# First layer of a two-layer transformer: a new order of its loop on all engines, the key copy moved from ScalarE to VectorE, the output chain one step longer

**Trace summary.** The page is one execution under the profiler, slowest core; times in us unless marked ns, Lnnn a source line. Parts: engine busy times, 40 slices in busy tenths (PEclk is TensorE's granted clock), DMA queues, the critical chain, the costliest instruction groups (busy, mean ns, idle before and its releaser), DMA issues.

```text
span 613.1 us, 12797 instructions
## 1 busy us (share of the span) xinstructions
PE 519.3 (85%) x3993; PEld 388.6 (63%) x3993; DVE 397.6 (65%) x1000; ACT 285.5 (47%) x540; POOL 305.3 (50%) x368
## 2 busy tenths in 40 slices
PE   3888888887999999999999999999999994428920
PEld 2455555544446788878887888888887883317920
DVE  3577777775767768776777677867886526682310
ACT  1444444554456665566556655665557421003400
POOL 1433333324158665676558655766577200027754
PEclk9999999996999999999999999999999995558975
DMA  8400000000120000000000000000000004002221
GB/s 305 183 1 0 0 0 0 0 2 1 34 105 2 1 1 2 1 0 0 0 0 0 0 0 0 0 0 0 0 0 0 1 2 143 0 14 48 40 26 17
DMA packets 10920, 14.18 MB, mean 23 GB/s; under 512 B 912, under 2 KB 9488, under 8 KB 10512
## 3 DMA queue, kind: packets, MB, share of 16 engines
q1 hardware_dynamic: 8080, 11.71, 5.5%
q0 software_dynamic: 2816, 2.16, 2.6%
HBM read 10.66 MB, written 3.21 MB: 23 GB/s over the span
## 4 chain that ended last, share of the span: by engine, by line
PE 63%; issue 13%; DVE 11%; POOL 7%; DMA 3%; ACT 2%; DVEq 1%; SPq 0%; POOLq 0%; ACTq 0%
PE PS L307 9%; PE PS L521 9%; PE PS L536 7%; PE PS L546 4%; PE PS L618 3%; PE PS L341 3%; PE PS L550 3%; PE PS L547 3%; DVE mneg L1052 3%; PE PS L330 3%; PE PS L761 3%; PE PS L524 3%; PE PS L773 2%; PE PS L594 2%; PE PS L724 2%
## 5 line engine op out<-in xcount | busy, mean ns | idle before, releaser
L1616 POOL TENSOR_TENSOR rq<-sse,mhalf 128x8 f32<-128x8 f32 x64 | 105.2, 1644 | 7.9 <-POOL sse L1612 5.7
L521 PE MATMUL PS<-QT,KT 64*128 64x128 f32 x512 | 73.9, 285 | 0.0
L521 PEld LDWEIGHTS PS<-QT,KT 64*128 64x128 f32 x512 | 61.7, 187 | 14.6 <-issue 14.4
L1690 POOL TENSOR_TENSOR diag<-identb,mneg 128x512 bf16<-128x512 bf16 x64 | 66.1, 1055 | 3.9 <-DVE mneg L1243 3.9
L879 ACT ACTIVATE qr<-PS 128x512 f32<-128x512 f32 x64 | 38.5, 602 | 60.1 <-DVE qn L1234 43.7
L536 PE MATMUL PS<-Va,EX 128*128 128x65 f32 x512 | 62.5, 270 | 0.0
L536 PEld LDWEIGHTS PS<-Va,EX 128*128 128x128 f32 x512 | 61.2, 192 | 1.1
L1226 DVE TENSOR_REDUCE ss<-sq 128x8 f32<-128x512 f32 x64 | 43.6, 682 | 21.6 <-ACT sq L882 21.6
L910 ACT ACTIVATE EX<-PS 128x512 f32<-128x512 f32 x64 | 38.4, 600 | 40.0 <-PE PS L524 40.0
L1234 DVE TENSOR_TENSOR qn<-qr,rq 128x512 f32<-128x512 f32 x64 | 55.7, 891 | 1.0
L1627 POOL TENSOR_TENSOR Km<-kb,K 128x512 bf16<-128x512 bf16 x16 | 16.8, 1047 | 67.3 <-DVE kb L1046 67.3
(11 more groups left out here) (205 smaller groups left out, 1167.6 us busy)
## 6 DMA issues: line engine op xcount, KB each, us to landing
FC<-in_fc SPq DMA_DIRECT2D x2, 2048.0 KB, 11.8
FC<-in_wqkv SPq DMA_DIRECT2D x1, 1536.0 KB, 8.3
rows<-R SPq DMA_DIRECT2D x1, 1088.0 KB, 6.2
out<-X SPq DMA_DIRECT2D x1, 1024.0 KB, 5.1
X<-in_x SPq DMA_DIRECT2D x1, 896.0 KB, 7.2
W<-in_w SPq DMA_DIRECT2D x2, 256.0 KB, 8.2
Wout<-in_wout SPq DMA_DIRECT2D x1, 512.0 KB, 9.4
B2S<-in_b2s SPq DMA_DIRECT2D x1, 512.0 KB, 10.3
```

Source lines behind the costliest of these rows:

```text
L521: nc.tensor.matmul(PS[:, g % 2, 128 * i:128 * i + 128], KT[rows64(h), h // 2, :], QT[rows64(h), h // 2, :], start=(i == 0), stop=False, sk ...
L1616: Q.tensor_tensor(o, ve, mhalf[:, 0:w], ALU.pow).then_inc(s_out, 1)
L1690: Q.tensor_tensor(diag[:, GH * g:GH * g + GH, :], identb[:, :].unsqueeze(1).to_broadcast([128, GH, 128]), mneg[:, GH * g:GH * g + GH].unsq ...
```

**Old kernel.**

- time, median of 3 runs: 616.02 us (615.49 to 616.23)
- the profiled execution: time, span: 614.87 us, 613.1 us
- granted TensorE clock, mean: 0.934
- TensorE matmul busy: 519.3 us (85%)
- VectorE busy: 397.6 us (65%)
- ScalarE busy: 285.5 us (47%)
- GpSimd busy: 305.3 us (50%)
- `scoresT0` (L330), first and last start: 20.0 and 135.6 us
- `maxima0` (L1052): 32 calls, 39.0 us, mean 1220 ns

**Reference program.**

```python
# layer 0, for x of 16 blocks x 128 tokens x 128 features, 16 heads of 8
h = _layernorm(x) * (1.0 + scale1) + shift1
Q = (h @ Wq + bq).reshape(B, N, NHEAD, HEAD_DIM)
K = (h @ Wk + bk).reshape(B, N, NHEAD, HEAD_DIM)
V = (h @ Wv + bv).reshape(B, N, NHEAD, HEAD_DIM)
scores = jnp.einsum('bqhd,bkhd->bhqk', Q, K) / np.sqrt(HEAD_DIM).astype(np.float32)
attn = jax.nn.softmax(scores, axis=-1)
attn_out = jnp.einsum('bhqk,bkhd->bqhd', attn, V).reshape(B, N, D_MODEL)
attn_out = attn_out @ Wo + bo
x = x + gate1 * attn_out
...
# then a feed-forward part, and layer 1: attention with 16 heads of 64, and 8 experts that
# each take the 256 tokens with the largest gate
```

**Modification.** TensorE's step gets a new order: the projection of the output and the value projection come right behind the transposed scores, the two loop scores are among the first three `values0`, and `values_back` and `turn_o0` come late. `project_o0` is done for block b-2 instead of b-1, and so is VectorE's `gate_o0`. The key's copy goes from ScalarE to VectorE, at the head of the step, and `project_qk0` is split. VectorE takes gate, hidden and add ahead of the maxima, and `scale_o0` behind them. ScalarE takes `bias_o0` last. The step that follows the pipeline is adapted.

```diff
@@ -381,12 +381,14 @@
                     pe.wait_ge(S["a_kT"], n * 1)
                 transposed(PS[:, 6, 0:128], xn[:, :]).then_inc(S["a_xT"], 1)
 
-            def project_qk0(n):
+            def project_k0(n):
                 pe.wait_ge(S["a_hT"], n * 1 + 1)
+                nc.tensor.matmul(PS[:, 6, 128:256], Wqkv0[:, 128:256], hT[:, :], start=True, stop=True)\
+                    .then_inc(S["a_qk"], 1)
+
+            def project_q0(n):
                 if later(n):
                     pe.wait_ge(S["a_v"], n * 1)
-                nc.tensor.matmul(PS[:, 6, 128:256], Wqkv0[:, 128:256], hT[:, :], start=True, stop=True)\
-                    .then_inc(S["a_qk"], 1)
                 nc.tensor.matmul(PS[:, 5, 0:128], Wqkv0[:, 0:128], hT[:, :], start=True, stop=True)\
                     .then_inc(S["a_qk"], 1)
 
@@ -402,31 +404,34 @@
                 if attn:
                     scoresT0(b)
                 if tail2:
-                    turn_a0(u)
-                if attn:
-                    values0(b, 0)
-                if tail:
-                    values_back(t)
-                if attn:
-                    values0(b, 1)
+                    project_o0(u)
                 if scored:
-                    scores0(n, 0)
-                if tail:
-                    turn_o0(t)
-                if attn:
-                    values0(b, 2)
-                    values0(b, 3)
-                if scored:
-                    scores0(n, 1)
                     project_v0(n)
                 if front:
                     turn_x0(f)
+                if tail2:
+                    turn_a0(u)
+                if attn:
+                    values0(b, 0)
+                if scored:
+                    scores0(n, 0)
+                if attn:
+                    values0(b, 1)
+                    values0(b, 2)
+                if scored:
+                    scores0(n, 1)
                 if tail:
-                    project_o0(t)
+                    values_back(t)
+                if attn:
+                    values0(b, 3)
+                if front:
+                    project_k0(f)
                 if scored:
                     put_max0(n, 0)
                 if front:
-                    project_qk0(f)
+                    project_q0(f)
+                if tail:
+                    turn_o0(t)
                 if scored:
                     put_max0(n, 1)
 
@@ -476,8 +481,9 @@
             front_ff(0)
             step0(B - 1, True, False, False, True, True)
             pe.wait_ge(ld_w2, 64)
+            project_o0(B - 2)
+            hidden_ff(0, 0)
             turn_a0(B - 2)
-            hidden_ff(0, 0)
             values_back(B - 1)
             hidden_ff(0, 1)
             turn_o0(B - 1)
@@ -812,13 +818,6 @@
                     nc.scalar.activation(qT[:, :], PS[:, 5, 0:128], ACT.Identity, bias=p("bq"))\
                         .then_inc(S["a_qT"], 1)
 
-                def copy_kT():
-                    act.wait_ge(S["a_kb"], n * 1 + 1)
-                    if later(n):
-                        act.wait_ge(S["a_sT"], n * NG)
-                    nc.scalar.activation(kT[:, :], PS[:, 6, 128:256], ACT.Identity, bias=p("bk"))\
-                        .then_inc(S["a_kT"], 1)
-
                 def copy_values():
                     act.wait_ge(S["a_pv"], b * NG + NG)
                     if later(b):
@@ -847,15 +846,13 @@
                     exps(2)
                     exps(3)
                 if scored:
-                    copy_kT()
-                if tail:
-                    bias_o0()
-                if scored:
                     copy_v0()
                 if attn:
                     copy_values()
                 if front:
                     copy_qT()
+                if tail:
+                    bias_o0()
 
             step0(-2, False, False, True, False)
             step0(-1, False, True, True, False)
@@ -1045,9 +1042,12 @@
                     dve.wait_ge(S["a_km"], n * 1)
                 V.tensor_scalar_add(kb[:, :], PS[:, 6, 128:256], p("bk")).then_inc(S["a_kb"], 1)
 
+            def copy_kT(n):
+                if later(n):
+                    dve.wait_ge(S["a_sT"], n * NG)
+                V.tensor_scalar_add(kT[:, :], PS[:, 6, 128:256], p("bk")).then_inc(S["a_kT"], 1)
+
             def maxima0(n, q):
-                if later(n):
-                    dve.wait_ge(S["a_sT"], (n - 1) * NG + 2 * q + 2)
                 dve.wait_ge(S["a_s"], n * 2 + q + 1)
                 V.tensor_reduce(mneg[:, 2 * GH * q:2 * GH * q + 2 * GH],
                                 PS[:, 2 * q:2 * q + 2, :].rearrange("p g (h k) -> p (g h) k", h=GH), AX.X, ALU.max,
@@ -1075,20 +1075,21 @@
 
             def step0(b, scored, front, normed, stats, tail, tail2):
                 n, f, t, u = b + 1, b + 2, b - 1, b - 2
+                if scored:
+                    copy_kT(n)
+                if tail2:
+                    gate_o0(u)
+                if front:
+                    hidden0(f)
                 if tail2:
                     add_o0(u)
+                if scored:
+                    maxima0(n, 0)
+                    maxima0(n, 1)
                 if tail:
                     scale_o0(t)
-                if scored:
-                    maxima0(n, 0)
-                if front:
-                    hidden0(f)
-                if scored:
-                    maxima0(n, 1)
                 if front:
                     copy_kb(f)
-                if tail:
-                    gate_o0(t)
                 if normed:
                     norm0(b + 3)
                 if stats:
```

More of the change, by code:

```diff
@@ L404, in step0 @@
                 if tail2:
+                    project_o0(u)
+                if scored:
+                    project_v0(n)
+                if front:
+                    turn_x0(f)
+                if tail2:
                     turn_a0(u)
@@ L410, in step0 @@
                 if attn:
-                    values0(b, 1)
-                if scored:
-                    scores0(n, 0)
-                if tail:
-                    turn_o0(t)
-                if attn:
-                    values0(b, 2)
                     values0(b, 3)
-                if scored:
-                    scores0(n, 1)
-                    project_v0(n)
                 if front:
-                    turn_x0(f)
-                if tail:
-                    project_o0(t)
+                    project_k0(f)
                 if scored:
```

**After the run.** The edit saved 1.4% of the run time.

The changed kernel takes 607.13 us (median of 4 runs, 606.01 to 608.24) against 615.75 us for the kernel before in the same comparison: a ratio of 0.9857, 95% interval 0.9839 to 0.9875. It is 8.6 us faster, where 5 us had been predicted. The profiled execution took 606.01 us, with a span of 604.2 us (before 613.1).

The account below looks back on a forecast made before the run. A chain of waits through TensorE's queue bounds the 7.77 us step; VectorE's new chain sums to 6.70 plus 0.7 handovers, 7.4 us. Over some 14 of 16 blocks this saves 5 us: 611.0 us, between 607.0 and 615.2.

Parts of the forecast that it names:

- a chain through TensorE's queue: First layer's loop before the change: waits from values through output turns, scores, projections, second maxima and rank-one add make 7.77 us.
- The step sum: First layer's loop after the change: VectorE's operations sum to 6.70, plus 0.7 for handovers, giving 7.4 us, 0.37 less.
- handovers and register arithmetic: Ahead of VectorE's four early operations (key copy, gate, hidden, add) in the loop step: estimated at 0.7 us.
- 3.39 summed: Loop step up to the first maxima: scores 1.14, handover 0.06, three operations at 0.40 each, add 0.29, handovers 0.7.
- The two maxima up to the reciprocal: VectorE's two maxima in the loop step, run back to back: entered at 2.44 us.
- start of reciprocal to turn: Behind the maxima in the loop step, from reciprocal start to the start of the output's turn: 0.64 us.
- The turn: Turn of the output between second maxima and its rank-one add: 0.28 us, an estimate below its 0.33.
- the rank-one adds: Last rank-one adds at the end of the loop step, ahead of the next scores: 0.65 us.
- a few tenths at the end: End of the first layer's loop: the longer output chain gives back a few tenths of the 5 us saved.
- What follows starts earlier by as much: Code behind the first layer's loop: it starts earlier by as much as the loop saves, about 5 us.
- The strongest way to the other side: Loop step: GpSimd's query mask holds gate and hidden; step grows about 0.7 to 8.1 us, kernel ends near 621 us.

**Why the prediction was right in direction and wrong in size.**

The kernel became 8.6 us faster (615.75 to 607.13); 5 had been predicted. The main cause: TensorE's waits within a step of the first layer's loop went away. Its matmuls were busy about 100 us from the first scores to the last in both kernels, in 115.2 us before and in 102.2 after. The loop step fell from 7.77 to 6.83 us, and the last transposed scores came 13.3 us earlier (135.6 to 122.3 us). Of that 4.4 us were lost again by the end of the span.

- **What bounds the step before: right.** The prediction had a chain through TensorE's queue to the second maxima and the next scores. The second maxima began 1.1 us after the first had ended, because the hidden copy waited for a turn late in TensorE's queue. With half of each maxima's work left out, the kernel before still idled 1.30 us on VectorE there, and its step fell from 7.77 to 7.23. Moving the key copy to VectorE alone left the step at 7.77 and the kernel at 618.21 us.
- **The step sum: wrong in size.** The prediction added VectorE's operations at full length plus 0.7 us of "handovers and register arithmetic" and came to 7.40 us; 6.83 was measured. This sum is the step of the prediction that failed, and its 0.57 us are spread over several terms. From the start of the scores to the first maxima, 3.23 us were measured against 3.39 summed (0.16): of the 0.7 for handovers 0.54 was needed, 0.24 of it idle ahead of the hidden copy and 0.26 ahead of the first maxima, both waits for TensorE. The add, which had to wait for nothing, started 0.33 us after the hidden copy, which takes 0.41: such an operation starts before the one ahead has ended. The two maxima up to the reciprocal took 2.27 instead of 2.44 (0.17), and start of reciprocal to turn 0.62 instead of 0.64 (0.02). The turn cost TensorE 0.17 instead of 0.28, and the rank-one adds 0.54 instead of 0.65 (0.11 each), since TensorE goes on with the next product before the last is finished. So the mis-sized terms are the handovers (0.16) and, more, the maxima, the turn and the rank-one adds (0.41 with the reciprocal), which were entered at or near their full length though the next operation starts before they end.
- **Why it could not be much less than 6.83: not seen.** The prediction summed VectorE's chain only. TensorE's queue, start to start and without its waits for others, is by estimate about 6.6 us in both kernels: 7.77 less 0.46 for the exponentials, 0.42 for the maxima, 0.25 for the hidden copy and 0.07 for other short ones before; 6.83 less 0.13 and 0.15 for gate and scaling after. With half of the maxima's work left out of the changed kernel VectorE's two maxima lost 0.98 us and the step 0.17: 6.66. So the change used up nearly all that reordering could give here. That VectorE is not the limit is shown by this; that TensorE's queue is rests on the estimate, since no run took work off TensorE.
- **The longer output chain: seen as a cost only.** It was charged with "a few tenths at the end", and what it gives was not named. With projection and gate of the output put back one step earlier, the changed kernel took 613.28 us and its step 7.43, since the projection then waited for ScalarE's bias and VectorE's gate for the projection (1.32 us). So without the longer chain most of the gain is gone, though 2.8 us of that run's loss stand in a first step whose matmuls ran slower. The early key copy is as necessary: back on ScalarE, behind the exponentials, it made TensorE wait 1.91 us for the turn beside it in PSUM, and the kernel took 651.11 us.
- **"What follows starts earlier by as much": wrong.** Behind the loop the gate, now one step later in VectorE's queue, stands behind weight sums and statistics; from the last scores to the last add TensorE waited three times for it, 2.80, 0.57 and 1.70 us (before, 0.60 for gates and 3.06 for adds there). The lead shrank from 13.3 to 12.5 us at the last add and to 10.9 at the second layer's loop. TensorE's idle time up to there grew by 1.9 us, from 4.6 to 6.5, while its busy time grew by only 0.5. Moving the first of these gates forward removed 2.29 us of its wait but raised the next to 7.29; the last add then came 3.1 us later and the second layer's loop 3.0, while the kernel's median was 608.02 us. So in that profile a delay there was passed on, but no run removed these waits, and that they cause the 2.4 us lost there is argued, not shown. The other 2.2 us lie among the experts, where the code is the same: the clock rose later.
- **The strongest way to the other side did not happen.** The prediction named it: GpSimd's query mask would hold back what VectorE now does at the head of the step. The mask ran from 95.65 to 96.69; the gate ran wholly within it and took 0.41 us (0.40 before), the key copy beside it 0.35, and the hidden copy started at its end, 0.24 us after VectorE had last been busy. That pause is no hold by the mask: the copy began 0.28 us after the end of the turn that it waits for (96.40 to 96.68), as in the kernel before, where no mask ran (110.31 to 110.59). The Trainium skill, SBUF — State Buffer, section Who interferes with whom, says that a VectorE instruction with at most one SBUF input, outside the two-port modes, does not contend with GpSimd; by that rule, this trace agrees, since gate and key copy read their tile from PSUM.

Two misses partly cancel in the time, and that is luck: the step was put 0.57 us too long, about 8 us in all, and 4.4 us were lost behind the loop and not foreseen.

**What to carry to other kernels.**

When two engines hand work back and forth in a loop, sum the queue of each, start to start and without its waits: a step cannot be shorter than the larger sum, and it says how much a reordering can give before anything is tried. Sum starts, not durations plus handovers. A lengthened software pipeline shows its price behind the loop, where the one-off code stands in the same queues; and a reordering has parts that gain nothing alone (the key copy) but cost everything when missing.

**What the runs showed of the hardware.**

- **A short wait in every step, and a clock that fell.** With the key copy back on ScalarE, TensorE was idle 1.9 us in each step of about 8.5, and the granted clock fell to 0.72 and 0.67 over stretches of 10 us, between the two levels of 1.2 and 2.4 GHz, and steps went from 8.45 to 10.99 and 11.54 us. With the waits of the kernel before (0.46 and 0.42 in 7.77 us) it stayed at 1.00. The Trainium skill, TensorE: Matmul & The Clock Gate, section HAM oscillation — how this bites in real kernels, describes such a swing between the two levels in a kernel whose TensorE waits in every pass of its loop, there for transfers; the trace of the kernel with the key copy on ScalarE agrees on the swing, with waits for another engine.
- **Equal code among the experts took 28.6 or 30.4 to 31.0 us**, first to last start of the second product. It was 28.6 in the profiles of the kernel before, of the half maxima after the change and of the short output chain, and 30.4 to 31.0 in the other five. In the kernel before the granted clock was 0.97 from 556 to 561 us, the stretch in which this product starts; in the changed one it was still 0.50 from 545 to 550, and 0.96 only in the next 5 us:

```profile
540.00:545.00 5.00, 4.27 (x11) 3.08 (x12) 0.54 (x1) 0.84 (x2) 3.78 (x5) 0.50 0.24 56
545.00:550.00 5.00, 4.50 (x20) 4.01 (x20) 0.54 (x1) 0.84 (x2) 3.78 (x5) 0.50 0.23 56
550.00:555.00 5.00, 4.36 (x23) 3.58 (x22) 1.41 (x5) 2.78 (x7) 1.89 (x2) 0.96 0.11 28
```

  This is the changed kernel, columns as above. It is worth about 2 us either way. The ten runs of the kernel before with only the key copy moved show a split of the same size: four at 615.81 to 616.88 us and six at 618.18 to 619.31. A comparison of kernels within 0.3% of each other has to look at it.
- **VectorE's normalisation of a block**, 1.05 us in each loop step before, took at most 0.35 in every block of the changed kernel. Before, the gate stood between the bf16 copy of the key (`copy_kb`) and the normalisation, so GpSimd's mask had started first (104.79 against 104.86); now the normalisation starts first (100.63 against 100.81). That took 0.7 us off VectorE's queue in each step, as a side effect of moving the gate.
